# The tail of a metaformer layer: way back by single tiles, mlp sums taken one gelu pair later, statistics ahead of z, early projections split

### Which function is being tuned?

```python
# x: (8, 32, 32, 384); 12 heads of 32, one image a core
x = x + attention(_ln_c(x)) @ W_proj          # softmax attention times a group weight, columns normalised
t = _to_tokens(x)
w_fc, w_proj = kron(c_fc_1, c_fc_2), kron(c_proj_1, c_proj_2)   # 384 -> 1536 -> 384, each of rank 32
t = t + gelu(_ln_t(t) @ w_fc.T) @ w_proj.T
```

### What was edited?

In `weigh_values`, each of the two early projections now stands ahead of the values of its own tile (94 and 95), where both stood ahead of tile 95. ScalarE's `take_mlp` moves from behind gelu 8 and 14 to behind gelu 9 and 15, where `take_z` also stands. `back_to_tokens` takes one tile; tile 5 moves from behind pair 23 to behind the last `mlp_out`. On VectorE, the statistics of tile t come ahead of the first z step of tile t - 1, and their aggregate ahead of its second.

```diff
@@ -103,8 +103,9 @@
-TAKE_Z, TAKE_MLP = (4, 9, 15), (8, 14, 20)
-PROJECT_AT, BACK_AT = (3, 5, 8), (11, 17, 23)
+TAKE_Z, TAKE_MLP = (4, 9, 15), (9, 15, 20)
+PROJECT_AT = (3, 5, 8)
+BACK_AT = {11: (0, 1), 17: (2, 3), 23: (4,)}
 TURN_AT = {5: (2, 3), 10: (4,), 11: (5,), 16: (6,), 17: (7,)}
 OUT_AT = {9: (0, 1, 2), 15: (3, 4, 5), 21: (6, 7, 8)}
 STEPS = TILES + LAG + AV_LAG + 2
@@ -943,9 +944,8 @@
 
             def weigh_values(j):
                 hd, m = divmod(j, TT)
-                if j == TILES - 1:
-                    for t in range(BY_HAND):
-                        project_early(t)
+                if j >= TILES - BY_HAND:
+                    project_early(j - TILES + BY_HAND)
                 if j == 0:
 
                     pe.wait_ge(alt_free, FILL_TURNS // 2)
@@ -1028,18 +1028,17 @@
                                    hidden_s[:, pair % HIDDEN, half * CW:(half + 1) * CW], start=(n == 0), stop=(n == KC - 1))
                 mm.then_inc(p_mm, 1)
 
-            def back_to_tokens(c):
-
+            def back_to_tokens(t):
+
+                c, i = divmod(t, CHUNK)
                 pe.wait_ge(p_ev, c + 1)
-                for i in range(CHUNK):
-                    t = CHUNK * c + i
-                    if t < len(TILE_BANKS):
-
-                        pe.wait_ge(y_ok, TT)
-                    else:
-                        pe.wait_ge(out_ok, t - len(TILE_BANKS) + 1)
-                    pe.matmul(ps[:, TILE_BANKS[t % len(TILE_BANKS)], 0:DIM], mlp_part[:, c % 2, i * P:(i + 1) * P],
-                              p2_s[:, :], start=True, stop=True).then_inc(e_mm, 1)
+                if t < len(TILE_BANKS):
+
+                    pe.wait_ge(y_ok, TT)
+                else:
+                    pe.wait_ge(out_ok, t - len(TILE_BANKS) + 1)
+                pe.matmul(ps[:, TILE_BANKS[t % len(TILE_BANKS)], 0:DIM], mlp_part[:, c % 2, i * P:(i + 1) * P],
+                          p2_s[:, :], start=True, stop=True).then_inc(e_mm, 1)
 
 
             project_last(0)
@@ -1059,12 +1058,12 @@
                     project(5 + PROJECT_AT.index(q))
                 for t in TURN_AT.get(q, ()):
                     turn(t)
-                if q in BACK_AT:
-                    back_to_tokens(BACK_AT.index(q))
+                for t in BACK_AT.get(q, ()):
+                    back_to_tokens(t)
             for r in range(CHUNKS * KC - KC, CHUNKS * KC):
                 mlp_out(r)
-            for c in range(len(BACK_AT), CHUNKS):
-                back_to_tokens(c)
+            for t in range(TT - CHUNK - 1, TT):
+                back_to_tokens(t)
 
         @block.vector
         def _(dve):
@@ -1216,14 +1215,14 @@
                 dve.wait_ge(pj_mm, t + 1)
                 dve.tensor_tensor(y[:, t, :], ps[:, TILE_BANKS[t % len(TILE_BANKS)], 0:WIDE], y[:, t, :],
                                   ALU.add).then_inc(y_ok, 1)
-                if t >= 1:
-                    z_hi(t - 1)
                 dve.wait_ge(y_ok, t + 1)
                 mark(dve.bn_stats(y_stats_s[:, t, 0:6], y[:, t, 0:DIM]))
                 if t >= 1:
-                    z_lo(t - 1)
+                    z_hi(t - 1)
                 settle()
                 dve.bn_aggr(y_stats_s[:, t, 6:8], y_stats_s[:, t, 0:6]).then_inc(y_stat, 1)
+                if t >= 1:
+                    z_lo(t - 1)
             z_hi(TT - 1)
             z_lo(TT - 1)
             for t in range(TT):
```

### What did one profiled run look like?

The page is one execution under the profiler, slowest core; times in us unless marked ns, Lnnn a source line. Parts: engine busy times, 40 slices in busy tenths (PEclk is TensorE's granted clock), DMA queues, the critical chain, the costliest instruction groups (busy, mean ns, idle before and its releaser), DMA issues.

```text
span 345.0 us, 6144 instructions; the slowest of 8 cores (338.2 to 345.0 us)
## 1 busy us (share of the span) xinstructions
PE 324.4 (94%) x2006; PEld 202.8 (59%) x2006; DVE 276.6 (80%) x512; ACT 253.6 (74%) x396; POOL 162.7 (47%) x368
## 2 busy tenths in 40 slices
PE   0699989999999999999999999999999999999896
PEld 0466868656665566666655655655566564544562
DVE  1765686999898988988999999999998996565732
ACT  1143498978879888788888798889988887641682
POOL 2690500563683674445765646634443535552300
PEclk9999699999999999999999999999999999998999
DMA  6966760406008271160242803406231040000023
GB/s 174 303 228 142 177 141 5 92 2 139 16 4 188 58 159 40 33 153 18 46 105 51 182 18 79 105 20 152 48 77 30 4 94 16 7 11 11 3 74 110
DMA packets 14096, 28.59 MB, mean 83 GB/s; under 512 B 4176, under 2 KB 8944, under 8 KB 13936
## 3 DMA queue, kind: packets, MB, share of 16 engines
q1 hardware_dynamic: 13776, 27.68, 32.5%
q10 hardware_dynamic: 288, 0.52, 0.7%
HBM read 6.08 MB, written 1.57 MB: 22 GB/s over the span
## 4 chain that ended last, share of the span: by engine, by line
PE 84%; DVE 6%; ACT 4%; DMA 3%; issue 3%; POOL 0%; SPq 0%; DVEq 0%; POOLq 0%
PE ps L909 17%; PE ps L956 14%; PE ps L928 12%; PE ps L890 11%; PE ps L824 6%; PE ps L832 4%; PE ps L758 4%; DVE attn L1182 3%; DMA y<-x 3%; PE ps L857 2%; ACT neg_s L683 2%; PE ps L1015 2%; DVE neg_s L1171 2%; PE ps L1027 2%; PE ps L1041 2%
## 5 line engine op out<-in xcount | busy, mean ns | idle before, releaser
L683 ACT ACTIVATE neg_s<-neg_s,neg_max 128x1024 f32<-128x1024 f32 x96 | 110.6, 1152 | 36.8 <-DVE neg_s L1171 36.2
L1171 DVE TENSOR_SCALAR_CACHE_REDUCE neg_s<-ps 128x1024 f32<-128x1024 f32 x96 | 116.7, 1219 | 20.3 <-PE ps L890 18.5
L1182 DVE CUSTOM_DVE_ANT_0 attn<-ps,attn 128x1024 f32<-128x1024 f32 x96 | 116.9, 1218 | 11.6 <-ACT attn L667 8.2
L667 ACT ACTIVATE attn<-ps 128x1024 f32<-128x1024 f32 x96 | 97.2, 1012 | 8.8 <-PE ps L909 8.1
L532 POOL TENSOR_TENSOR crec<-csum,minus_one 128x1 f32<-128x1 f32 x96 | 52.6, 548 | 81.4 <-DVE csum L1182 81.3
L928 PE MATMUL ps<-gb_st,ga_st 96*128 96x512 f32 x192 | 71.3, 452 | 1.6 <-DVE csum L1182 1.5
L909 PE MATMUL ps<-q_st,k_st 98*128 98x512 f32 x192 | 70.4, 448 | 0.1
L956 PE MATMUL ps<-attn,vc 128*32 128x256 f32 x768 | 61.1, 391 | 0.2 <-POOL vc L541 0.2
L890 PE MATMUL ps<-k_st,q_st 96*128 96x512 f32 x186 | 60.8, 408 | 0.1
L909 PEld LDWEIGHTS ps<-q_st,k_st 98*128 98x128 f32 x192 | 28.5, 188 | 39.6 <-issue 27.2
L890 PEld LDWEIGHTS ps<-k_st,q_st 96*128 96x128 f32 x186 | 34.9, 192 | 8.4 <-DVE neg_s L1171 0.6
(11 more groups left out here) (116 smaller groups left out, 349.1 us busy)
## 6 DMA issues: line engine op xcount, KB each, us to landing
q_st<-q_hi SPq DMA_DIRECT2D x24, 128.0 KB, 2.3
k_st<-k_hi SPq DMA_DIRECT2D x24, 128.0 KB, 2.4
ga_st<-g_hi SPq DMA_DIRECT2D x24, 128.0 KB, 2.3
gb_st<-g_hi SPq DMA_DIRECT2D x24, 128.0 KB, 2.3
y<-x SPq DMA_DIRECT2D x4, 384.0 KB, 9.8
q_st<-q_lo SPq DMA_DIRECT2D x12, 128.0 KB, 2.3
k_st<-k_lo SPq DMA_DIRECT2D x12, 128.0 KB, 2.4
ga_st<-g_lo SPq DMA_DIRECT2D x12, 128.0 KB, 2.3
```

Source lines behind the costliest of these rows:

```text
L667: act.activation(attn[:, j % RING, :], wide(st_bank(j)), ACT.Exp).then_inc(st_exp, 1)
L683: act.activation(neg_s[:, s % COPIES, :], neg_s[:, s % COPIES, :], ACT.Exp, bias=neg_max[:, s:s + 1], scale=-1.0, accum_out=row_sum[:, s:s ...
L1171: dve.tensor_scalar(neg_s[:, s % COPIES, :], wide(s_bank(s)), -1.0, 3.4e38, ALU.mult, ALU.min, accum_out=neg_max[:, s:s + 1]).then_inc(s_m ...
L1182: dve.tensor_tensor_reduce(a, wide(gg_bank(j)), a, 1.0, 1e-8, ALU.mult, ALU.add, csum[:, j:j + 1]).then_inc(a_ok, 1)
```

### What were the times without the change?

| what | value |
|---|---|
| median time of three runs | 346.42 us |
| profiled execution, its own time | 346.81 us |
| span of its slowest core (core 0) | 345.0 us |
| spans of cores 1 to 7 | 338.2, 343.2, 339.7, 342.0, 339.9, 343.5, 343.2 us |
| mean granted TensorE clock, cores 0 to 7 | 0.985, 1.000, 0.985, 1.000, 0.985, 1.000, 0.990, 0.990 |
| busy on core 0: TensorE, VectorE, ScalarE, GpSimd | 324.4, 276.6, 253.6, 162.7 us |
| granted clock of core 0, 314 to 316 us and 316 to 318 us | 0.64 and 0.51 |

### Faster or slower?

The edit hardly moved the run time (+0.43%).

The changed kernel takes 347.95 us (median of nine runs) beside 346.4 us for the kernel before; the ratio is 1.0043, with a 95% interval of 1.003 to 1.0056. It is slower by 0.43%, about 1.5 us, and stays inside the range that was given. Of each kernel's nine runs two were in a slower state, some 3 to 6% longer, and are left out of the ratio.

What follows compares the result with a forecast made beforehand. The prediction took the slowest core's tail to be bound by TensorE; its terms, 1.4 - 0.6 + 0.2 - 0.2, gave 0.8 us slower, 347.2 us, with a range of 345.9 to 348.4 us.

Steps and rivals of the forecast that it cites:

- Two waits of 0.7 us: At two ways back in the tail, TensorE waits for mlp sums copied after z: 1.4 us more.
- Tile 5's way back moved behind the last sums: Half of a two-tile way back leaves the path into the 0.49 us wait for the copy: 0.5 to 0.65 us less.
- Stores that run into one another: At the end, the store of tiles 4 and 5 starts later and runs into the last two: perhaps 0.2 us back.
- Early projections split: Splitting the early projections only fills the small gap ahead of the values: 0.2 us less.
- Statistics ahead of z: Speeds up VectorE, but half-clock projections, 1.39 us for one, hold the slowest core's chain: no gain.
- no half-clock stretch in the tail of the slowest core: Denser TensorE work ahead of the last head spares about 2 us on core 0: near 345.2 us; chance of faster 0.20.

### Why was the prediction right, and which terms were mis-sized?

The prediction was 0.8 us slower, 347.2 us; the changed kernel took 347.95 us, 1.5 us more than the kernel before. The main cause was named rightly. In the changed kernel ScalarE takes the mlp sums behind the same gelu as the next z, and its loop has z first. The copy of z waits for a turn that TensorE makes directly ahead of the way back, and the way back (`back_to_tokens`) needs the sums. So TensorE stands idle for 0.72 us at two ways back, and no later work gives it back: from reaching the first way back to the start of the third, core 0, the slowest, needs 10.90 us instead of 8.88 us, and every other core 10.85 us or more instead of 8.9 us. With the move of the sums alone the kernel before went from 346.71 to 348.88 us. With the whole change but the sums put back it took 346.51 us. With the sums left late, but taken ahead of z, it took 346.33 us, with no wait. So the cause is shown from both sides: put in alone it costs about as much as the whole change, and with it taken out no loss is left that the runs can tell from zero.

The terms of the sum, one by one:

- **Two waits of 0.7 us, 1.4 us together.** The wait was right (0.72 us), but the price of one stop was 1.0 us, and of both 2.02 us. The missing 0.27 us of each is the start of the way back, its first weight load (0.19 us) above all: its weights are the copied sums, so the load can start only after the copy, and it is no longer hidden under the turn before. From its first weight load to its end a way back of two tiles takes 1.56 us either way; without the wait, 0.27 us of that lie under the turn (with the sums taken ahead of z the load began at 327.88 us and the turn ended at 328.15 us), so that only 1.29 us show. The kernel before already held that number: its last way back, which waits for a copy, took 1.57 us. On this the Trainium skill (page "TensorE: Matmul & The Clock Gate", Part 2, "Step-by-step: what each phase is for") says that weight loads are pulled ahead so that the next tile's weights load while this tile's matmul runs; the trace agrees, with 1.29 us where that was possible and 1.56 us where it wasn't.
- **Tile 5's way back moved behind the last sums, 0.5 to 0.65 us less.** It gave 0.23 us, where 0.6 us stood in the sum. Ahead of the last sums it took 0.65 us off as forecast (0.74 us where two tiles had taken 1.39 us). Behind them it cost 0.47 us again, from the end of the last sums to VectorE's last addition 2.51 us instead of 2.04 us: only 0.45 us of the 0.74 us fit into the wait for the copy, and tile 7, which uses the same PSUM bank as tile 5, now waits 0.10 us for tile 5's addition and then takes 0.90 us instead of 0.74 us.
- **Stores that run into one another, 0.2 us more.** This did not happen: from the last addition's start to the end the two kernels took 2.85 and 2.83 us.
- **Early projections split, 0.2 us less.** The stretch from the last steps to the last head's projection became 0.08 us shorter: the gap ahead of the values went, but the two projections, 1.59 us on the chain before, take 0.90 us each when they stand apart.
- **Statistics ahead of z, nothing on this core.** Right, and the traces show why. On core 0 the first projections of the tail ran at the lower clock level (1.2 GHz; granted 0.50 from 314 to 316 us in the changed kernel), 1.39 us for one instead of 0.70 us, and from the last head's projection to the first way back TensorE needed 15.95 us before and 15.93 us after.

The forecast sum was +0.8 us; the times show +1.5 us, and core 0's changed stretch +1.7 us (its span grew by 1.3 us, as 0.4 us had been gained ahead of any changed work). The difference is 0.6 us too little for the two stops, 0.4 us too much for tile 5 and 0.1 us too much for the early projections; the 0.2 us for a store that cost nothing offset part of it by luck. The way in which the time could have fallen, no half-clock stretch in the tail of the slowest core, did not come about: in each of the seven runs that went into the ratio the slowest core had a mean granted clock of 0.985, as core 0 had before. It was also priced too high, at 2 us: in the kernel before, cores with that stretch needed 15.91 to 15.95 us from the last head's projection to the first way back, and cores without it 15.17 to 15.19 us, 0.75 us less.

### What carries over to other kernels?

When a piece of work moves in an in-order list, look at what now stands directly ahead of it: here the price was what that neighbour waits for (0.72 us a stop), not how far the piece had moved. When an engine is made to wait for data that it loads as weights, count the load as well as the wait; look in the profile for the same operation once after a wait and once without, as the two durations give the price. A gain on an engine for which only the cores at full clock wait doesn't reach the metric as long as the slowest core is held by something else.

### What did the runs show that was not expected?

The new order on VectorE is a real gain, but on cores that do not set the time. VectorE's additions of the projections on a core at full clock are 1.93 us apart in the kernel before (core 1), with 0.46 us of waiting for GpSimd in each:

```profile
310.59 0.56 DVE L1217 TENSOR_TENSOR y<-ps,y 128x416 f32<-128x416 f32 x1
311.61 0.25 DVE L1202 TENSOR_SCALAR g_hi<-y,y_rstd 128x64 fp32r<-128x64 f32 x1 [0.46 <-POOL y_rstd L573]
...
312.52 0.56 DVE L1217 TENSOR_TENSOR y<-ps,y 128x416 f32<-128x416 f32 x1
```

With statistics ahead of z they are 1.58 us apart and the wait is gone (the changed kernel with the sums taken ahead of z, core 0, which ran at full clock in that run):

```profile
310.95 0.58 DVE L1216 TENSOR_TENSOR y<-ps,y 128x416 f32<-128x416 f32 x1
...
312.05 0.24 DVE L1201 TENSOR_SCALAR g_hi<-y,y_rstd 128x64 fp32r<-128x64 f32 x1
...
312.53 0.58 DVE L1216 TENSOR_TENSOR y<-ps,y 128x416 f32<-128x416 f32 x1
```

On cores at full clock the stretch from the last head's projection to the first way back fell from 15.18 to 14.50 us, by 0.68 us. On the slowest core of that run, core 6, it was 15.85 us, since its first projections ran at half clock. With the new order the half-clock stretch therefore costs a core about 1.4 us (15.85 to 15.97 us on all cores that have it), where it cost 0.75 us before: what VectorE no longer takes, the clock does. Two windows of that run show the two kinds of core from the same point of the work, 1.70 us behind the start of the last head's projection (busy us of PE, PEld, DVE, ACT and POOL with their counts, then the granted clock, the DMA share and GB/s); core 0 first, core 6 behind it:

```profile
308.72:310.72 2.00, 1.99 (x6) 1.19 (x7) 1.93 (x6) 0.00 (x0) 0.74 (x2) 1.00 0.12 33
...
314.00:316.00 2.00, 1.98 (x3) 1.17 (x4) 1.93 (x6) 0.00 (x0) 0.74 (x2) 0.50 0.12 33
```

Both show TensorE busy nearly all the time, and one of them at half clock, with three matmuls in the window instead of six. Which cores have such a stretch changes from run to run: core 0 had it in both first profiles and not in this one. What decides it was not tried.

Most of what separates the cores comes earlier. In the same run core 0 begins the last head's projection at 307.02 us and core 6 at 312.30 us. Cores 0 and 3 had a granted clock of 1.00 from 30 to 40 us and begin it at 307.0 and 307.7 us; the other six had 0.67 to 0.75 there and begin it at 310.8 to 312.3 us. So the lag goes with a low-clock stretch ahead of anything that this change touches; that all of it comes from there was not tested.
